# Rebuilding the edge preprocessing of a two-layer graph kernel: sampled edge ranges, interleaved edge words, checks on ACT, ranks by shifted comparisons

## The diff under test

Only the part ahead of the flag is rebuilt; the fast path behind it keeps its code except for its first steps.

- Edge ranges: of the 53,125 sorted destinations every 17th is sampled, which makes 3,125. One comparison of all samples with all tile borders, one sum and one matrix product give a lower bound of where each tile's edges begin.
- Windows: the host stores the five words of an edge (source, destination, type, next destination, weight) side by side, so a window is 128 runs of 18 x 5 words instead of 4 x 128 runs of 18, and the weights come with it.
- Buckets take ten VectorE operations on the windows. An edge outside its tile gets a bucket of 0 or below, which matches no key.
- The rank of an edge is the count of its bucket up to its row (a triangular matrix product of the marks), less the later edges of its own row with the same bucket (17 comparisons of the row with itself shifted), summed in PSUM by TensorE.
- The checks of ranges become sums of Relu(x - limit) and Relu(-x - limit) on ACT. GpSimd compares next destinations, makes row numbers and the low part of x; ACT scales that part behind the flag.

```diff
@@ -465,8 +478,8 @@
 
             eng.wait_ge(starts_ready, 1)
             def window(t, start):
-                eng.dma_start(win[:, :, bass.ds(t * J, J)],
-                              edges[:, bass.ds(start, WINDOW)].rearrange("a (p j) -> p a j", j=J)).then_inc(WIN_IN[queue], 16)
+                eng.dma_start(win[:, bass.ds(t * J, J), :],
+                              edge_rows[bass.ds(start, WINDOW), :].rearrange("(p j) a -> p j a", j=J)).then_inc(WIN_IN[queue], 16)
 
             at = lambda t: eng.value_load(start_i[0:1, one(t)], min_val=0, max_val=E - WINDOW)
             triples = (end - first) // 3
@@ -476,10 +489,19 @@
             for t in range(first + 3 * triples, end):
                 window(t, at(t))
 
+        def windows_landed(eng):
+
...
+        def windows_landed(eng):
+
+            for queue, tiles in enumerate(np.diff((0, *WINDOW_SHARES, TILES)).tolist()):
+                eng.wait_ge(WIN_IN[queue], 16 * tiles)
+
+        win_src, win_dst, win_typ, win_next = (win[:, :, k] for k in range(4))
...
-            sp.dma_start(dst_all, dst.rearrange("(p c) -> p c", p=P)).then_inc(DST_IN, 16)
+            sp.dma_start(sampled_i, dst_samples.rearrange("(p c) -> p c", p=P)).then_inc(DST_IN, 16)
...
-            iota(tile_limits, [[-P, SIGNS]]).then_inc(limits_made, 1)
-            pool.wait_ge(limits_made, 1)
-            nc.gpsimd.tensor_scalar(tile_limits, tile_limits, 0.5, None, ALU.add).then_inc(limits_made, 1)
+            iota(limit_row, [[P, TILES]]).then_inc(limits_made, 1)
+            nc.gpsimd.memset(strides_f, float(STRIDE)).then_inc(limits_made, 1)
...
+            iota(rank_iota, [[1, RANKS], [0, 2]], base=1).then_inc(ident_made, 1)
 
             window_loads(pool, 2, WINDOW_SHARES[1], TILES)
-            with pool.Fori(0, TILES) as t:
-                start = pool.value_load(start_i[0:1, one(t)], min_val=0, max_val=E - WINDOW)
-                pool.dma_start(win_w[:, one(t), :].rearrange("p a j -> p (a j)"),
-                               ew[bass.ds(start, WINDOW)].rearrange("(p j) -> p j", j=J)).then_inc(WINW_IN, 16)
-            iota(rank_iota, [[1, RANKS], [0, 2]]).then_inc(ident_made, 1)
+            windows_landed(pool)
+            nc.gpsimd.tensor_tensor(next_step, win_next, win_dst, ALU.subtract).then_inc(next_compared, 1)
+            pool.wait_ge(high_ready, 1)
+            nc.gpsimd.tensor_tensor(x_low.rearrange("p (t f) -> p t f", f=F), x_sb[:], xhl[:, :, 0:F],
+                                    ALU.subtract).then_inc(low_made, 1)
+            nc.gpsimd.tensor_scalar(tripled, win_src, R, None, ALU.mult).then_inc(tripled_made, 1)
+            pool.wait_ge(tripled_made, 1)
+            nc.gpsimd.tensor_tensor(rel_row, tripled, win_typ, ALU.add).then_inc(rows_made, 1)
             nc.gpsimd.memset(buckets, 0.0).then_inc(buckets_cleared, 1)
...
 
-            act.wait_ge(DST_IN, 16)
-            act.wait_ge(limits_made, 2)
-            for t in range(1, SIGNS):
-                nc.scalar.activation(signs, dst_all, ACT.Sign, bias=tile_limits[:, t:t + 1],
-                                     accum_out=sign_sums[:, t:t + 1]).then_inc(signs_summed, 1)
-                act.wait_ge(signs_summed, t)
-
             window_loads(act, 1, WINDOW_SHARES[0], WINDOW_SHARES[1])
             act.wait_ge(X_IN, 16)
             act.wait_ge(consts, 1)
             nc.scalar.activation(xhl[:, :, 0:F], x_sb[:], ACT.Copy).then_inc(high_ready, 1)
+            windows_landed(act)
+            nc.scalar.activation(src_1, win_src, ACT.Copy, bias=2.0 * P + 1.0).then_inc(src_shifted, 1)
+            nc.scalar.activation(half_w, win_w, ACT.Copy, bias=0.5, scale=0.5).then_inc(weights_halved, 1)
+
+            checked = [0]
+
+            def sum_outside(checks, limit):
+
+                for sign in (1.0, -1.0):
+                    n, width = checks.shape
+                    if checked[0]:
+                        act.wait_ge(limit_step, checked[0])
+                    nc.scalar.activation(unused[0:n, 0:width], checks, ACT.Relu, bias=limits[0:n, limit:limit + 1], scale=sign,
+                                         accum_out=outside[0:n, checked[0]:checked[0] + 1]).then_inc(limit_step, 1)
+                    checked[0] += 1
+
+            sum_outside(x_sb[:].rearrange("p t f -> p (t f)"), 0)
+            act.wait_ge(W_IN, 16 * 9)
+            sum_outside(w1s[:], 1)
+            sum_outside(w1n[:], 1)
+            for h, (first, end) in enumerate(TILE_HALVES):
+                act.wait_ge(prefixes_counted, h + 1)
+                n = (end - first) * KEYS
+                nc.scalar.activation(
+                    up_to[:, first:end, :].rearrange("p t (b c) -> p (t b) c", c=2),
+                    ps[0:ROWS, (2 + h) * BANK:(2 + h) * BANK + n].rearrange("p (b c) -> p b c", c=1).broadcast_to([ROWS, n, 2]),
+                    ACT.Copy).then_inc(prefixes_kept, 1)
+            for checks, limit in ((w2[:], 1), (w2t[:], 1), (b1a[:], 2), (b1b[:], 2), (win_w, 3)):
+                sum_outside(checks, limit)
+            act.wait_ge(limit_step, checked[0])
+            act.sem_inc(limits_checked, 1)
+            for h, (first, end) in enumerate(TILE_HALVES):
+                totals = ps[0:1, (2 + h) * BANK:(2 + h) * BANK + (end - first) * KEYS]
+                act.wait_ge(limit_step, checked[0] + 2 * h)
+                nc.scalar.activation(unused[0:1, 0:(end - first) * KEYS], totals, ACT.Relu, bias=limits[0:1, 4:5],
+                                     accum_out=flag_f[0:1, 1 + h:2 + h]).then_inc(limit_step, 1)
+                act.wait_ge(limit_step, checked[0] + 2 * h + 1)
+                nc.scalar.activation(unused[0:1, 0:(end - first) * KEYS], totals, ACT.Copy, scale=-1.0,
+                                     accum_out=flag_f[0:1, 4 + h:5 + h]).then_inc(limit_step, 1)
+            act.wait_ge(scale_ready, 1)
+            nc.scalar.activation(weights_of[:, :, 0, :], scale.rearrange("p (r c) -> p r c", c=2), ACT.Copy,
+                                 scale=WEIGHT_SCALE).then_inc(weights_high, 1)
+            act.wait_ge(limits_summed, 1)
+            act.wait_ge(limit_step, checked[0] + 4)
+            nc.scalar.activation(unused[0:1, 0:16], ps[0:1, 4 * BANK:4 * BANK + 16], ACT.Copy,
+                                 accum_out=flag_f[0:1, 0:1]).then_inc(flag_parts, 1)
+            act.wait_ge(ranks_summed, 1)
+            nc.scalar.activation(rank.rearrange("p t j -> p (t j)"), ps[0:ROWS, 7 * BANK:7 * BANK + COLS],
+                                 ACT.Copy).then_inc(rank_kept, 1)
 
             act.wait_ge(flag_ready, 1)
             fits = act.value_load(flag_i[0:1, 0:1], min_val=0, max_val=1)
@@ -694,6 +771,9 @@
                     act.sem_inc(y_kept, 1)
                 act.sem_inc(blocks_kept, GROUPS)
 
+                act.wait_ge(low_made, 1)
+                nc.scalar.activation(xhl[:, :, F:2 * F], x_low.rearrange("p (t f) -> p t f", f=F), ACT.Copy,
+                                     scale=LOW).then_inc(pairs_ready, 1)
                 act.wait_ge(buckets_cleared, 1)
 
                 def keep_sorted(t, k):
...
@@ -889,119 +970,82 @@
 
 
             dve.wait_ge(DST_IN, 16)
-            step(V.memset(before_lim, 0.0))
-            for t in range(SIGNS, TILES):
-                step(V.tensor_scalar(below, dst_all, float(t * P), None, ALU.is_lt, ALU.add,
-                                     accum_out=before_lim[:, t:t + 1]))
-
-            dve.wait_ge(signs_summed, SIGNS - 1)
-            step(V.tensor_scalar(before_lim[:, 1:SIGNS], sign_sums[:, 1:SIGNS], -0.5, CHUNKS / 2, ALU.mult, ALU.add))
-            V.memset(rank, 0.0).then_inc(starts_counted, 1)
+            step(V.tensor_copy(sampled, sampled_i))
+            dve.wait_ge(limits_made, 1)
+            step(V.tensor_tensor(below, sampled.rearrange("p (a c) -> p a c", a=1).broadcast_to([P, TILES, SAMPLES]),
+                                 limit_row.rearrange("p (t a) -> p t a", a=1).broadcast_to([P, TILES, SAMPLES]), ALU.is_lt))
+            V.tensor_reduce(below_count, below, AX.X, ALU.add).then_inc(starts_counted, 1)
             dve.wait_ge(starts_summed, 1)
-            V.tensor_scalar(start_i[:], ps[0:1, 7 * BANK:7 * BANK + TILES], float(E - WINDOW), None,
-                            ALU.min).then_inc(starts_ready, 1)
-
-
-
-            def count_outside(c, checks, limit):
-                n, width = checks.shape
-                step(V.tensor_scalar(is_out[0:n, 0:width], checks, limit, None, ALU.is_gt, ALU.add,
-                                     accum_out=outside[0:n, 2 * c:2 * c + 1]))
-                step(V.tensor_scalar(is_out[0:n, 0:width], checks, -limit, None, ALU.is_lt, ALU.add,
-                                     accum_out=outside[0:n, 2 * c + 1:2 * c + 2]))
-
-            dve.wait_ge(X_IN, 16)
-            step(V.memset(outside, 0.0))
-            count_outside(0, x_sb[:].rearrange("p t f -> p (t f)"), X_LIMIT)
-
-
-            for queue, tiles in enumerate(np.diff((0, *WINDOW_SHARES, TILES)).tolist()):
```

(245 more changed lines are left out.)

65 lines of the change are left out of this document (38 added, 27 removed).

## The program it belongs to

```
deg = segment_sum(ones, dst);  mean(h) = segment_sum(h[src], dst) / max(deg, 1)
h  = relu(x @ W_self1 + mean(x) @ W_neigh1 + b1)
x1 = layernorm(x + h @ W_self2 + mean(h) @ W_neigh2 + b2)
msg(e) = (x1[src] @ W[type].T) * ((weight + 1) / 2 if type == 1 else 1)
z  = segment_sum(msg, dst) + x1
z  = relu((z - running_mean) * rsqrt(running_var + 1e-5) * gamma + beta)
out = layernorm(x1 + z)
```

## Baseline

| | |
|---|---|
| time, median of 3 | 746.51 us |
| profiled execution | 745.37 us, span 743.8 us |
| busy: PE, DVE, ACT, POOL | 601.3, 573.4, 360.7, 272.9 us |
| chain that ended last, by engine | PE 30%, POOL 26%, issue 19%, DVE 18% |
| edge ranges known, by VectorE's last operation on them | from 14.64 us |
| first VectorE operation on the windows | 30.23 us |
| flag, last VectorE operation | 90.39 us |

### Its profile

One profiled execution on the slowest core, in us unless ns is written; L12 is line 12 of the kernel. 1 busy time (PEld: TensorE's weight loads), 2 busy tenths in 40 slices (PEclk: granted clock), 3 DMA queues, 4 the chain that ended last, 5 costly groups with the idle time before them and its releaser, 6 DMA issues.

```text
span 743.8 us, 18311 instructions
## 1 busy us (share of the span) xinstructions
PE 601.3 (81%) x5755; PEld 550.5 (74%) x5755; DVE 573.4 (77%) x1271; ACT 360.7 (48%) x1243; POOL 272.9 (37%) x277
## 2 busy tenths in 40 slices
PE   0052356689898899999999898898989898988995
PEld 0031155588888899989999688898989898988995
DVE  4799899999999965546798479777777778778672
ACT  5100011166666656643333675664666467555762
POOL 2454000000000000000000178777777777777772
PEclk9996655579999999999999999999999999999999
DMA  3600000010000011001411211212221221122121
GB/s 94 77 5 5 12 26 0 0 42 14 16 15 12 15 54 63 1 1 32 144 57 54 66 44 41 58 48 53 56 51 48 56 56 48 50 53 57 48 55 36
DMA packets 33707, 30.92 MB, mean 42 GB/s; under 512 B 14228, under 2 KB 29330, under 8 KB 33657
## 3 DMA queue, kind: packets, MB, share of 16 engines
q0 software_dynamic: 7936, 14.66, 8.1%
q1 hardware_dynamic: 20969, 15.29, 7.0%
q10 hardware_dynamic: 4752, 0.33, 0.5%
HBM read 20.90 MB, written 9.36 MB: 41 GB/s over the span
## 4 chain that ended last, share of the span: by engine, by line
PE 30%; POOL 26%; issue 19%; DVE 18%; DMA 2%; ACT 2%; SPq 1%; DVEq 1%; PEldq 0%; POOLq 0%; ACTq 0%
POOL big L641 26%; PE ps L1606 9%; PE ps L1493 4%; DVE pairs L1052 4%; PE ps L1617 2%; PE ps L1684 2%; DVE big L1024 2%; PE ps L1662 2%; PE ps L1591 1%; PE ps L1592 1%; DVE big L962 1%; PE ps L1556 1%; ACT big L678 1%; DMA big<-in_edges 1%; DVE big L963 1%
## 5 line engine op out<-in xcount | busy, mean ns | idle before, releaser
L691 ACT ACTIVATE big<-ps 125x125 f32<-125x125 f32 (+3 forms) x864 | 265.9, 374 | 102.0 <-PE ps L1520 43.6
L641 POOL DMA_INDIRECT big<-y_table,big x216 | 239.0, 1107 | 125.7 <-issue 125.7
L1662 PE MATMUL ps<-big,x_sb 125*128 125x125 f32 x650 | 125.3, 274 | 0.0
L588 POOL IOTA big<- 128x256 f16 (+4 forms) x6 | 4.7, 795 | 291.6 <-PE ps L1606 291.2
L1662 PEld LDWEIGHTS ps<-big,x_sb 125*128 125x128 f32 x650 | 97.5, 190 | 3.6
L1660 PE MATMUL ps<-big 125*128 125x250 f16 x338 | 91.5, 271 | 6.2 <-ACT big L691 6.2
L1646 PE MATMUL ps<-big 128*128 128x250 f16 x338 | 93.5, 280 | 0.6 <-ACT features L691 0.6
L1052 DVE TENSOR_TENSOR pairs<-slots 128x3584 bf16<-128x3584 f16 (+1 forms) x50 | 92.2, 1886 | 1.7 <-issue 1.5
L1661 PE MATMUL ps<-big 125*128 125x250 f16 x338 | 90.7, 268 | 0.0
L691 ACT ACTIVATE slots<-ps 128x125 f32<-128x125 f32 (+6 forms) x125 | 26.1, 247 | 112.8 <-PE ps L1493 108.1
L1606 PEld LDWEIGHTS ps<-pairs,big 125*125 (+1 forms) x625 | 69.4, 136 | 8.6 <-issue 3.9
(11 more groups left out here) (216 smaller groups left out, 1028.4 us busy)
## 6 DMA issues: line engine op xcount, KB each, us to landing
y_table<-features SPq DMA_DIRECT2D x25, 187.5 KB
big<-y_table,big POOLq DMA_INDIRECT x216
x_sb<-in_x SPq DMA_DIRECT2D x1, 1562.5 KB
means_dram<-slots SPq DMA_DIRECT2D x25, 62.5 KB
out<-big SPq DMA_DIRECT2D x12, 125.0 KB
pairs<-means_dram SPq DMA_DIRECT2D x1, 687.5 KB
slots_dram<-slots SPq DMA_DIRECT2D x1, 650.0 KB, 3.0
big<-slots_dram SPq DMA_DIRECT2D x1, 650.0 KB, 4.1
```

Of the source, the lines that this page charges most:

```text
L641: pool.indirect_dma_start(out=feat_t[:, u, j * F:(j + 1) * F], out_offset=None, in_=y_table, in_offset=bass.IndirectOffsetOnAxis(ap=idx_t[ ...
L691: copy = lambda o, a: nc.scalar.activation(o, a, ACT.Copy)
L1662: mm(ps[:, FULL:FULL + P], x1_self[:, u, :] if first else x_sb[:, b - 1, :], a1[:, at, :], start=first, stop=last).then_inc(block_used, 1)
```

## Timing with the edit

The edit saved 2.8% of the run time.

The kernel took 726.14 us (median of four runs, 724.32 to 727.74) against 746.53 us before: the ratio is 0.972, with a 95% interval of 0.969 to 0.975. That is faster by 20.4 us, about half of the 42.5 us that were forecast, and outside the range of 695 to 715 us. The profiled execution took 727.74 us, with a span of 726.1.

What follows compares the result with a forecast made beforehand. Preprocessing was taken as a serial prefix, VectorE almost alone: last window at 19 us plus 28 of VectorE puts the flag near 47 to 48 instead of 90.6, 43 us gained, perhaps 1 given back; 704 us, range 695 to 715.

Steps and rivals of the forecast that it cites:

- the buckets: On VectorE, right after the last window lands: ten 450-word operations, put at 5.8 us.
- the windows: Loads ahead of VectorE's chain: a fifth of the packets, sent 7 us earlier, the last at 19 us, 11 earlier.
- the products: On VectorE, after the shifted comparisons and before the last six 450-word operations: put at 6.2 us.
- stays inside: GpSimd's split of x, at twice VectorE's 3.4 us, runs beside VectorE's chain without lengthening the way to the flag.
- GpSimd's split held up by VectorE's passes: Before the flag: the split delayed, or over ten times slower, flag past 90 us, kernel about 750 us; slower 0.02.
- Marks, copy and shifted comparisons: On VectorE, after the ten 450-word operations: marks 6.2 us, copy and 17 shifted comparisons about 5.
- the last operations and the flag: End of VectorE's chain before TensorE reads the flag: six more 450-word operations 3.7 us, the flag 1.

## Afterwards

### Why the prediction missed its range

The direction and the place were right: the kernel gained where the preprocessing lies, 22.5 us at the flag (read at 68.1 us instead of 90.6), and 20.4 us in the time, 746.53 to 726.14. The forecast was 704 us, a gain of 42.5, with a range of 695 to 715. Three terms of its sum were mis-sized: the buckets by 9.8 us, the windows by 8.6 and the products by 4.5. The other terms came out 1.7 us shorter, and together that is the 21 us by which the flag missed its forecast of 47 us.

**The largest cause: GpSimd's new work stood in VectorE's way, 8.5 us.** The prediction put the ten operations that make the buckets at 5.8 us. GpSimd's split of x (x less its high f16 part) it took at twice VectorE's 3.4 us, which came out (6.78), but it put its cost at nothing: the split "stays inside". The ten operations took 15.6 us. A 450-word operation that needs 0.38 us by itself lasted 6.23, until 0.24 us after GpSimd's 6.78 us split ended; four others lasted 0.6 to 1.0 us longer than without GpSimd beside them. With the split and what follows it on GpSimd held back until VectorE's comparisons were done, and nothing else changed, the ten took 7.1 us. Of the 1.3 left above 5.8, 0.9 is one more operation beside GpSimd (1.85 us instead of 0.97), and the rest operations that read the windows' words with a stride, 0.97 us and not 0.64. The prediction had named only the reverse, GpSimd's split held up by VectorE's passes, and as an unlikely way to a slower kernel; VectorE held up by GpSimd was no term of the sum.

In these runs the two engines did not share the time but took turns by whole instructions. With the split held back, a product that began 0.2 us ahead of it kept its 5.65 us and the split waited; the next product then waited for the split and ended one full length after it (5.0 us). The Trainium skill states this as a rule: by its page "SBUF — State Buffer", section "Who interferes with whom", VectorE and GpSimd share one port pair under an exclusive lock, for which an operation in a two-port mode contends, and one with two SBUF inputs if GpSimd reads SBUF as well; issue order decides who blocks. The trace agrees for the held operation (6.23 us against 0.38) and for the first product. But who began first did not always go first: with the products also shortened to 6.3 us, the split waited for a second product that began 3.0 us after it. Issue order alone does not account for that, and what does is open.

**The windows came 8.6 us later than the forecast of 19 us.** The prediction let the windows share the DMA engines with x and put nothing on the queue in which they stand. The engines were at most 66% busy in any 5 us up to 25 us, but the load of x stood ahead of nine of the windows in SyncE's queue. Before, the ranges came at 14.8 us and SyncE sent its windows from 17.3 us on, 15.9 us after x, and no send was held. Now they were sent from 8.3 us on, and the first send took 8.32 us, until 15.2 us after x was sent. With x sent behind the windows, and nothing else changed, the first window operation came at 19.80 us, and the long send moved to the load behind x (13.74 us, until 14.2 us after x). The Trainium skill has a page on this, "DMA: Bandwidth & Descriptors", section "Queues, rings and completion order": on each DMA engine descriptors are consumed in ring order. The trace fits: in both orders it was the send right behind x that was held, and ACT's queue, which had no x in it, sent its nine windows in 9.54 us without a stop. How much fits in a queue before a send is held was not measured here.

**The products took 10.7 us and not 6.2.** The products multiply the marks (for each edge and each bucket a 1 or a 0) by the counts. The prediction priced them by the row of the marks, which have as many words. But their output is written with a stride from pair to pair, and that of the marks is not. Written in the order of the marks they took 6.3 us. That is no free gain: TensorE then reads with the stride, and its median product for the ranks rose from 262 to 392 ns, although the granted clock was 1.00 there and 0.69 to 0.96 in the change.

The other terms held. Marks, copy and shifted comparisons took 9.9 us (11.2 forecast), the last operations and the flag 4.3 (4.7). With GpSimd's work moved out of the stretch and the products in order, it was 29.4 us from the first window operation to the flag, against 28 forecast.

**Why taking out one cause gave little.** Each cause hid behind another engine. With the split held back alone the kernel took 724.23 us: the split met the products, which took 16.5 us instead of 10.7. With x sent behind the windows alone it took 724.48: VectorE waited 13.5 us for ACT, which had x late. With the products in order alone it took 722.18. With the split behind the flag alone the flag came 8.1 us earlier, but the first sorted record waited for the split, and the time was 725.65 (720.30 to 727.27). With the split behind the flag, the products in order and only 3 windows in SyncE's queue it was 719.35 us, 6.8 less than the change: 13.3 us gained at the flag, 8.3 at the start of the sort. So the 704 us of the forecast were not reached in any run. In that last run the windows still came 6.4 us behind the forecast; the sort started 10.0 us after the flag, and not 5.1 as before the change, since the rank sums on TensorE and then the split held the first record; and the stages from the second layer's aggregation to the end took 3.7 us more than before. A place for the split where VectorE waits anyway was not tried in it.

What stays open: of the 22.5 us at the flag 17.6 are left at the end of the profiled execution, which was the slowest of the four. The second layer's aggregation begins 22.5 us earlier and lasts as long; first the kernel before, then the kernel after:

```profile
L1606 PE MATMUL ps<-pairs,big x625: 270/272/323, 327.7 to 411.9; 125*125 125x256 f16 x157
```

```profile
L1657 PE MATMUL ps<-pairs,big x625: 270/273/323, 305.2 to 389.4; 125*125 125x256 f16 x157
```

From its start to the end it is 416.1 us before and 420.9 after. In the other kernels measured here that stretch takes 417.2 to 421.5, with the same code, and the change's four runs spread over 3.4 us. The gathers of the last stage lie there. From the start of the first to the start of the last of their 216 sends it is 303.6 us before and 306.5 after (304.8 to 306.9 in the other six), and from there to the end 14.9 and 16.5 (14.5 to 16.6). So 2.9 of the 4.8 us arise in the gathers and most of the rest behind them; what makes them vary was not tried.

### What to carry to other kernels

Work moved to GpSimd beside a VectorE chain is not off the path, however idle GpSimd looks: where the two take turns as here, price each VectorE operation that runs beside it at its own length plus what is left of GpSimd's instruction, and put GpSimd's long ones where VectorE waits for something else. With x sent behind the windows the split fell into such a wait by itself: it took 6.05 us, and the products behind it kept their 10.7. A send that moves earlier can come to stand behind a large transfer in its own queue, so read what is ahead of it at the new time. A row prices another pass only if words, types and strides are the same on both sides.

### What was not expected of the hardware

The turns were taken by whole instructions, so the loss depends on what is under way: the same split took 6.0 to 6.8 us when no long pass of VectorE was under way, and 11.2 and 12.9 us when it began 0.2 us behind VectorE's passes. Clearing a tile on GpSimd (2.26 us) did not lengthen VectorE operations on two inputs beside it (0.63 us each), while an iota (a fill with running numbers) of 1.52 us held a one-input f16 operation for 1.32 us instead of 0.28. A strided side cost both engines here: VectorE's products took 10.7 us instead of 6.3 for 11,700 words, TensorE's read of them 392 instead of 262 ns a product.
